# Prefix sums in nine tiles with the carry as a row inside, and three graphs in flight instead of two

**Profiler page.** The page is one execution under the profiler, slowest core; times in us unless marked ns, Lnnn a source line. Parts: engine busy times, 40 slices in busy tenths (PEclk is TensorE's granted clock), DMA queues, the critical chain, the costliest instruction groups (busy, mean ns, idle before and its releaser), DMA issues.

```text
span 2359.0 us, 32149 instructions
## 1 busy us (share of the span) xinstructions
PE 2160.9 (92%) x9456; PEld 1619.9 (69%) x9456; DVE 1400.0 (59%) x2799; ACT 1343.1 (57%) x2172; POOL 606.8 (26%) x799
## 2 busy tenths in 40 slices
PE   4779999898999999999999999999999998999865
PEld 3548677685867768686776858677685867768554
DVE  5327465574756657475665847557584755747455
ACT  1345575646556564656656565665656666465643
POOL 1131403224041331404133140413314041331400
PEclk6889999999999999999999999999999999999987
DMA  4261534525254362525436152543615354261521
GB/s 156 92 204 51 185 122 146 180 95 184 92 177 147 127 198 85 179 98 183 147 124 201 69 181 106 183 152 114 205 69 180 110 174 165 103 214 59 182 72 45
DMA packets 210684, 327.61 MB, mean 139 GB/s; under 512 B 35603, under 2 KB 118291, under 8 KB 210581
## 3 DMA queue, kind: packets, MB, share of 16 engines
q1 hardware_dynamic: 177812, 225.69, 29.3%
q0 software_dynamic: 32768, 100.88, 12.7%
HBM read 175.31 MB, written 151.20 MB: 138 GB/s over the span
## 4 chain that ended last, share of the span: by engine, by line
PE 75%; DMA 12%; issue 4%; DVE 4%; ACT 3%; SPq 1%; POOL 1%; POOLq 0%; ACTq 0%; DVEq 0%
PE ps L713 12%; PE ps L640 10%; PE ps L645 8%; PE ps L662 7%; PE ps L619 5%; PE ps L621 5%; PE ps L620 5%; PE ps L673 4%; DMA got<-sums,split_i 3%; DMA resid<-act_rows 3%; PE ps L703 3%; PE ps L653 2%; DMA sums<-s_out 2%; DMA out_dram<-y 2%; PE ps L582 2%
## 5 line engine op out<-in xcount | busy, mean ns | idle before, releaser
L713 PE MATMUL ps<-h,p 128*128 128x259 f32 x2048 | 463.5, 384 | 6.9 <-ACT p L844 5.0
L713 PEld LDWEIGHTS ps<-h,p 128*128 128x128 f32 x2048 | 389.5, 191 | 84.6 <-issue 23.9
L490 POOL DMA_INDIRECT sorted_rows<-hrow,rank_i x128 | 154.5, 1207 | 939.0 <-DVE rank_i L989 815.7
L1059 DVE SCALAR_TENSOR_TENSOR p<-alpha,key_rest,beta 128x512 f32<-128x512 f32 x256 | 189.0, 749 | 249.5 <-PE ps L713 212.4
L640 PE MATMUL ps<-h_sorted,steps 128*128 128x512 f32 x512 | 253.8, 605 | 13.1 <-POOL steps L508 13.0
L796 ACT ACTIVATE s_out<-ps 128x512 f32<-128x512 f32 x256 | 152.0, 594 | 162.3 <-PE ps L645 153.8
L662 PE MATMUL ps<-post,w_sb 128*128 128x256 f32 x1024 | 234.0, 382 | 1.3 <-DVE post L1019 1.3
L662 PEld LDWEIGHTS ps<-post,w_sb 128*128 128x128 f32 x1024 | 194.9, 191 | 31.4 <-DVE post L1019 4.6
L645 PE MATMUL ps<-s_out,ident 128*128 128x512 f32 x448 | 215.6, 592 | 0.0
L508 POOL TENSOR_SCALAR steps<-tri,e_key 128x128 f32<-128x128 f32 x256 | 110.0, 437 | 400.2 <-PE ps L640 211.5
L619 PE MATMUL ps<-wf_hi,act_hi 128*128 128x512 f32 x512 | 205.9, 402 | 0.0
(11 more groups left out here) (144 smaller groups left out, 3784.0 us busy)
## 6 DMA issues: line engine op xcount, KB each, us to landing
sums<-s_out SPq DMA_DIRECT2D x256, 256.0 KB, 3.1
h_sorted<-sorted_rows SPq DMA_DIRECT2D x64, 513.0 KB, 5.7
act_rows<-act_f SPq DMA_DIRECT2D x128, 256.0 KB, 2.0
resid<-act_rows SPq DMA_DIRECT2D x64, 512.0 KB, 5.7
x_in<-x_dram SPq DMA_DIRECT2D x32, 512.0 KB, 5.2
y<-x_dram SPq DMA_DIRECT2D x32, 512.0 KB, 4.4
out_dram<-y SPq DMA_DIRECT2D x32, 512.0 KB, 5.6
adj_in<-adj_dram SPq DMA_DIRECT2D x8, 512.0 KB, 3.3
```

Source lines behind the costliest of these rows:

```text
L713: last = pe.matmul(ps[:, q, 0:H2 + 1], p[:, n % RING, block_of(q)], h2[:, j, 0:H2 + 1], start=(j == 0), stop=(j == NT - 1))
L1059: dve.scalar_tensor_tensor(p[:, n % RING, :], alpha[:, nodes(h)], key_rest[:, j:j + 1], beta[:, nodes(h)], ALU.add, ALU.max).then_inc(p_to ...
```

**Starting point.**

| what | value |
|---|---|
| time, median of 3 runs | 2353.56 us (2348.65 to 2354.92) |
| the profiled execution's own time | 2360.72 us |
| its span in the trace | 2359.0 us |
| TensorE (PE) matmuls busy | 2160.9 us, 92% |
| VectorE (DVE) busy | 1400.0 us, 59% |
| ScalarE (ACT) busy | 1343.1 us, 57% |
| GpSimd (POOL) busy | 606.8 us, 26% |
| DMA moved | 327.61 MB, mean 139 GB/s |
| chain of work that ended last | PE 75%, DMA 12% |

**Reference program.**

```python
def _gat(inp, adj_mask, W, a):
    h = jnp.matmul(inp, W)
    F_ = h.shape[-1]
    f1 = jnp.matmul(h, a[:F_, 0])
    f2 = jnp.matmul(h, a[F_:, 0])
    e = jax.nn.leaky_relu(f1[:, :, None] + f2[:, None, :], ALPHA)   # ALPHA = 0.2
    if adj_mask is not None:
        e = jnp.where(adj_mask[None, :, :] > 0, e, NEG_INF)
    att = jax.nn.softmax(e, axis=2)
    h_prime = jnp.einsum('bij,bjf->bif', att, h)
    return jax.nn.elu(h_prime)
# one layer; B, N, Fin, H, O = 16, 1024, 256, 512, 256
out = relu(x @ mlp1_w + mlp1_b)
residual = out
out = elu(_gat(relu(out), None, W_fc, a_fc)) + residual
out = relu(out @ mlp2_w + mlp2_b)
residual = out
out = elu(_gat(relu(out), adj, W_hand, a_hand)) + residual
x = layernorm(x + relu(out))          # over features, eps 1e-5
```

**Patch.** The sorted rows are cut in nine tiles of 127 keys, and row 0 of each tile holds the carry. ScalarE copies the edge row of a tile's sums from PSUM into row 0 of the next tile (`cr`), whose triangular matrix has ones for it, so `preC` falls away. All 128 rows of a tile of sums are stored, and the gather index is worked out for tiles of 128. The alpha, beta and position rows are made by one transpose each, copied to SBUF, stored to DRAM and loaded back to all partitions (`abd`, `abl`, `srd`, `srl`). Steps `h` and `preT` share banks 4 and 5, `tr` has bank 6, `mlp2` and `res` bank 7. The residual rows land in `post` and the sum is made there; the elu tile lives in the second half of `got`. All lists are new, and steps reach up to three graphs back.

```diff
-    "PE": ... preT:0:0 preT:1:0 ... preC:2:0 preC:3:0 preT:4:0 den:0:0 preT:5:0 preC:4:0 ... att2:8:1 preT:9:0
+    "PE": ... preT:4:1 srow:0:2 preT:5:1 preT:6:1 mlp1:0:0 preT:7:1 preT:8:1 mlp1:1:0 preT:9:1 preT:10:1 ... preT:17:1
+          mlp1:2:0 mlp1:3:0 abt:0:2 ... att2:0:2 ... att2:15:2 mlp2:0:1 tr:2:1
+    "ACT": ... sev:7:1 cr:7:1 cr:8:1 sev:8:1 relu:1:0 cr:9:1 sev:9:1 sev:10:1 cr:10:1 ... sev:16:1 sev:17:1 ...
...
+KP = 127
+NK = 9
+NP = 2 * NK
...
-        s_out = over("s_out", [4, H], F32, 4)
+        s_out = over("s_out", [6, H], F32, 4)
...
-                        sp.dma_start(h_sorted[:, 2 * n:2 * n + 2, :], sorted_v[:, 2 * n:2 * n + 2, :])\
+                        sp.dma_start(h_sorted[:, n, :], sorted_dram[n * KP:n * KP + P, :])\
...
+                    elif kind == "abl":
+                        hold(ab_stored, T(16, 16, ahead))
+                        hold(p_top, T(16, 0, ahead))
+                        sp.dma_start(alpha_beta[:], row_dram[0:2, :].rearrange("(o s) n -> o (s n)", o=1)
+                                     .to_broadcast([P, 2 * N])).then_inc(ab_loaded, 16)
...
-                    elif kind in ("preT", "preC"):
+                    elif kind == "preT":
                         k, m = tile_sum(n)
-                        acc = ps[:, 4 + n % 3, :]
...
+                        wait(pe, step_ready, T(NP, n + 1, ahead))
+                        if n >= 2:
+                            wait(pe, sums_read, T(NP, n - 1, ahead))
+                            wait(pe, carry_put, T(NP - 2, n - 1, ahead))
+                        pe.matmul(ps[:, 4 + n % 2, :], steps[:, n % 3, :], h_sorted[:, k, 0:H], start=True, stop=True)\
+                          .then_inc(tri_done, 1)
...
+                        pe.transpose(ps[0:NT, 2, 0:P], key_pos[:], ident[:]).then_inc(seen_row_done, 1)
-                    elif kind in ("aspr", "bspr"):
+                    elif kind == "abt":
                         wait(pe, cols_ready, T(1, 1, ahead))
...
-                        for t in range(NT):
-                            last = pe.matmul(ps[:, bank + t // TH, block_of(t % TH)],
-                                             col[:, t:t + 1].to_broadcast([P, P]), ident[:], start=True, stop=True)
-                        last.then_inc(done, 1)
+                        pe.transpose(ps[0:2 * NT, 2, 0:P], ab_cols[:], ident[:]).then_inc(ab_done, 1)
...
+                    elif kind == "cr":
+                        k, _ = tile_sum(n + 2)
+                        wait(act, tri_done, T(NP, 9 if n == 7 else n + 1, ahead))
+                        act.activation(h_sorted[0:1, k, 0:H], ps[0:1, 4 + n % 2, :], ACT.Copy).then_inc(carry_put, 1)
```

More of the change, by code:

```diff
@@ L67 @@
[L67 to L70, removed]
+        v:2:2 comb:5:2 add:2:3 ranki:1:1 v:3:2 add:3:3 var:1:3 comb:6:2 max:4:2 shift:1:3 max:5:2 top:0:1 v:4:2
@@ L71 @@
+        msk:7:2 topm:9:2 topm:10:2 msk:8:2 msk:9:2 topm:11:2 comb:4:1 topm:12:2 rsum:0:2 msk:10:2 msk:11:2 topm:13:2
+        msk:12:2 msk:13:2 ranki:0:0 topm:14:2 add:0:2 topm:15:2 msk:14:2 msk:15:2 add:1:2 var:0:2 v:1:1 rank:4:0
+        shift:0:2 rank:5:0 rank:6:0 max:3:1 rsum:1:2 rank:7:0
         """,
@@ L90, in build @@
     TH = 4
-    assert FI == O and N == NT * P and KH == 4 and KO == 2 and KI == 2 and NB >= 6
+    assert FI == O and NK * KP >= N and N == NT * P and KH == 4 and KO == 2 and KI == 2 and NB >= 6
     HW = H + 1
     H2 = O + 2
-    sorted_dram = nc.dram_tensor("sorted_rows", [N, HW], F32, kind="Internal").ap()
-    sums_dram = nc.dram_tensor("sums", [N + 1, 2 * H], F32, kind="Internal").ap()
-    den_dram = nc.dram_tensor("den", [N, 2], F32, kind="Internal").ap()
+    sorted_dram = nc.dram_tensor("sorted_rows", [NK * KP + 1, HW], F32, kind="Internal").ap()
+    sums_dram = nc.dram_tensor("sums", [NK * P, 2 * H], F32, kind="Internal").ap()
+    row_dram = nc.dram_tensor("rows", [3, N], F32, kind="Internal").ap()
+    den_dram = nc.dram_tensor("den", [NK * P, 2], F32, kind="Internal").ap()
     act_dram = nc.dram_tensor("act1_rows", [NB, H, N], F32, kind="Internal").ap()
@@ L133, in build @@
         tie = sb("tie", [N + 7 * P], BF16, 2)
-        tri = sb("tri", [3 * P], F32, 4)
+        tri = sb("tri", [4 * P], F32, 4)
+        ones_below = sb("ones_below", [1], F32, 4)
+        carry_weight = sb("carry_weight", [NP], F32, 4)
         ident = sb("ident", [P], F32, 4)
-        b1_sb = sb("b1_sb", [KH], F32, 4)
-        b2_sb = sb("b2_sb", [KO], F32, 4)
-        b2_less = sb("b2_less", [KO], F32, 4)
+        small = sb("small", [39], F32, 4)
+        b1_sb = small[:, 0:4]
+        b2_sb = small[:, 4:6]
+        b2_less = small[:, 6:8]
+        add_pair = small[:, 8:10]
+        ones = small[:, 10:12]
+        neg_one = small[:, 12:13]
+        neg_half = small[:, 13:17]
+        top1 = small[:, 17:18]
+        neg_top = small[:, 18:20]
+        low2 = small[:, 20:21]
+        low2_all = small[:, 21:22]
+        lift = small[:, 22:23]
+        rsum2 = small[:, 23:27]
+        var_eps = small[:, 27:31]
+        rstd = small[:, 31:35]
+        shift = small[:, 35:39]
         v1_sb = sb("v1_sb", [KH, 2], F32, 4)
         v1_split = sb("v1_split", [KH, 4], F32R, 4)
[L141 to L144, removed]
         f1 = sb("f1", [NT], F32, 4)
-        top1 = sb("top1", [1], F32, 4)
-        neg_top = sb("neg_top", [2], F32, 4)
         gap = sb("gap", [NT], F32, 4)
         ratio = sb("ratio", [NT], F32, 4)
+        f2_col = sb("f2_col", [NT], F32, 4)
         rank_f = sb("rank_f", [NT], F32, 4)
@@ L155, in build @@
         split_f = sb("split_f", [NT], F32, 4)
[L156 to L159, removed]
+        split_scaled = sb("split_scaled", [NT], I32, 4)
+        split_tile = sb("split_tile", [NT], I32, 4)
+        tile_f = sb("tile_f", [NT], F32, 4)
+        split_row = sb("split_row", [NT], I32, 4)
+        e_key = sb("e_key", [NP], F32, 4)
+        e_sum = sb("e_sum", [NP], F32, 4)
+        den_sb = sb("den_sb", [NK, 2], F32, 4)
         den_got = sb("den_got", [NT, 2], F32, 4)
@@ L189, in build @@
         over.end = area
-        h_sorted = over("h_sorted", [NT, HW], F32, 4)
-        steps = over("steps", [4, P], F32, 4)
-        s_out = over("s_out", [4, H], F32, 4)
+        h_sorted = over("h_sorted", [NK, HW], F32, 4)
+        steps = over("steps", [3, P], F32, 4)
+        s_out = over("s_out", [6, H], F32, 4)
         assert over.end <= sb.end
@@ L203, in build @@
         area = sb.end
-        hrow = sb("hrow", [NT, HW], F32, 4)
+        post = sb("post", [2, KH, 2 * P], F32, 4)
         over = Map()
[L206 to L209, removed]
         over.end = area
@@ L235, in build @@
         got = sb("got", [4, 2 * H], F32, 4)
[L236 to L239, removed]
+        seen_junk = sb("seen_junk", [N], U8, 1)
+        seen_row = sb("seen_row", [N], F32, 4)
+        act2_t = sb("act2_t", [KO, 2, 2 * P], F32, 4)
         act2 = sb("act2", [NT, O], F32, 4)
         h2 = sb("h2", [NT, O + 4], F32, 4)
-        alpha = sb("alpha", [N], F32, 4)
-        beta = sb("beta", [N], F32, 4)
+        alpha_beta = sb("alpha_beta", [2, N], F32, 4)
+        rows_out = sb("rows_out", [P], F32, 4)
         p = sb("p", [RING, BANK], F32, 4)
@@ L268, in build @@
         y_stored = [sem("y_stored0"), sem("y_stored1")]
-        scattered, sorted_loaded = sem("scattered"), sem("sorted_loaded")
-        s_stored = [sem(f"s_stored{i}") for i in range(4)]
+        scattered = [sem(f"scattered{i}") for i in range(4)]
+        sorted_loaded, key_put = sem("sorted_loaded"), sem("key_put")
+        s_stored = [sem(f"s_stored{i}") for i in range(6)]
         den_stored, den_gathered = sem("den_stored"), sem("den_gathered")
+        e_half, carry_put = sem("e_half"), sem("carry_put")
+        ab_done, ab_ready, ab_stored, ab_loaded = sem("ab_done"), sem("ab_ready"), sem("ab_stored"), sem("ab_loaded")
+        seen_row_ready, seen_stored, seen_loaded = sem("seen_row_ready"), sem("seen_stored"), sem("seen_loaded")
         got_loaded = [sem(f"got_loaded{i}") for i in range(4)]
@@ L423, in iteration @@
                         if n == 0:
-                            hold(scattered, T(128, 128, ahead))
-                        sp.dma_start(h_sorted[:, 2 * n:2 * n + 2, :], sorted_v[:, 2 * n:2 * n + 2, :])\
+                            for i in range(4):
+                                hold(scattered[i], T(32, 32, ahead))
+                        sp.dma_start(h_sorted[:, n, :], sorted_dram[n * KP:n * KP + P, :])\
                           .then_inc(sorted_loaded, 16)
@@ L434, in iteration @@
                         if n == 0:
-                            for i in range(4):
-                                hold(got_loaded[i], T(32, 0, ahead))
-                        hold(sums_read, T(16, n + 1, ahead))
-                        sp.dma_start(sums_dram[k * P + m:(k + 1) * P + m, m * H:(m + 1) * H], s_out[:, n % 4, :])\
-                          .then_inc(s_stored[n % 4], 16)
```

(91 more changed lines are left out.)

310 lines of the change are left out of this document (148 added, 162 removed).

**Outcome.** The kernel now needs 2.7% more time.

The changed kernel takes 2417.11 us (2406.13 to 2427.38, 4 runs) beside 2354.24 us for the kernel before, a ratio of 1.0268 with a 95% interval of 1.0244 to 1.0292. It is slower, where 2175 us was forecast. The profiled execution took 2419.89 us, with a span of 2418.2 us.

The account below looks back on a forecast made before the run. TensorE was taken to bound the kernel: 15.3 us less per graph, then 3 us of waiting, gave a 125.5 us period. 2354 - 200 (16 x 12.5) + 20 gave about 2175 us, 8 times in 10 between 2115 and 2240.

Parts of the forecast that it names:

- What the change takes from TensorE comes off the period, as long as the other engines feed it.: TensorE, mid-kernel: carry matmuls (12.0 us) and spreads (5.0) go, two triangular steps add 1.7; 15.3 us less per graph.
- 3 us of waiting per graph: Triangular steps: ScalarE's two copies take 1.17 us against TensorE's 0.86; about ten steps stand with little between them.
- I charge 20 us: Start and end of the kernel: the deeper pipeline lengthens both, with TensorE half idle there; 20 us added once.
- The strongest way to the other side: Triangular steps: serial carry chain, 2.03 us for each of 18 steps, 21 us idle per graph, about 2465 us; slower 0.06.

**Why the prediction was wrong.**

The forecast was 2175 us; the kernel took 2417 us, 2.7% more than before.

**The main cause of the outcome.** The change moved the row of key positions from PSUM to SBUF, so that VectorE's eight masked maxima per graph (step `seen`) read two operands from SBUF, and it lets them run while GpSimd builds the weighted triangular matrices (step `T`) and gathers the denominators of the softmax (step `gden`). While they run, GpSimd's instructions are held off: in the graph looked at, three matrices in a row took 1.27 us each instead of 0.37, and a gather up to 2.00 instead of 1.02. The new list of GpSimd also puts the eight gathers among the last eight matrices; before, only the last matrix stood behind gathers. TensorE has little else to do between the triangular steps in the new order, and waits: 112 us for the matrices in the whole kernel, and 13 in the kernel before, there in a single wait in the first graph (15.6 us of the 112 are that one). With that operand alone put back in PSUM, at the same moment in the graph and with the trip through DRAM kept, the mean matrix fell from 526 to 376 ns, TensorE's wait to 48 us, and the kernel took 2318.7 us: 98 us less, and 1.6% faster than the kernel before. The held-off matrices cost that much only together with the gathers between them: with the gathers moved behind the matrices these still took 533 ns on average, but TensorE waited for them for 26 us only, 15 of it in the first graph.

The page "SBUF — State Buffer" of the Trainium skill, section "Who interferes with whom", has a rule for this: a VectorE instruction with two inputs in SBUF contends with a GpSimd instruction that reads SBUF, and one with at most one such input, outside the two-port modes, doesn't. The trace agrees for the matrices: 0.37 us beside maxima with one operand in SBUF and 1.27 beside those with two.

**"What the change takes from TensorE comes off the period, as long as the other engines feed it."** This is the step that failed, in its condition. The work did go: 1120 matmul instructions fewer. But the prediction looked at ScalarE and VectorE by their busy time, and at GpSimd, 26% busy, not at all. What counted was the order of GpSimd's short list and the time of each instruction in it: eight gathers of 1.0 us and more stand among the last eight matrices, and each matrix feeds a step that TensorE cannot pass. With seven of the eight gathers left out the kernel took 2303.9 us.

**"3 us of waiting per graph", from ScalarE's carry copies.** The prediction charged this for the copies that put a tile's edge row into the next tile. Their price was right: a copy took 574 ns where 579 was taken, and with the gathers moved behind the matrices the waits for ScalarE were 33.6 us in all, 2.1 us per graph. But the term stood for all of TensorE's new waiting, and was too small for that: in the changed kernel the triangular steps wait 8.0 us per graph (128.4 / 16), 7.0 of them for GpSimd (6.0 without the first graph's long wait) and 1.0 for ScalarE.

**No price was put on the clock.** The stretch behind such a wait runs slowly too: after 3.49 us of idleness and two more triangular instructions the granted clock was 0.50, the lower of its two levels (1.2 GHz), and four triangular instructions took 3.79 us instead of 1.72. Over the kernel the mean granted clock fell from 0.948 to 0.904. The period, from one graph to the next in the middle, came out at 142.25 us, where 125.5 was forecast and 138.8 was measured before.

**"I charge 20 us" for the longer start and end of the deeper pipeline** came out near: the two cost about 17 us. They split otherwise than thought, with the first masked attention 60 us later and the end some 43 us shorter.

**The strongest way to the other side**, a carry chain that runs serially in the triangular steps, named the right stretch but not the mechanism: TensorE waited 12.4 us in the whole kernel for carry copies, where 21 us per graph was the price. That its time (2465 us) came within 48 us of the measured one is luck.

**What stays open.** The operand accounts for 98 of the 242 us between forecast and measurement. With it back in PSUM the period is 136.0 us ((2049.95 - 418.32) / 12), still 10.5 above the forecast. Maxima with two operands in SBUF at the moment of the kernel before, when GpSimd was idle, were not tried. With the gathers behind the matrices and the rows spread by TensorE, which takes both the conflict and most of the wait for matrices away, the time was 2345 us at a period of 137.65. TensorE's idle time then stands in several places (51 us before the triangular steps, 49 us before the first attention's `h`), and no run here isolates the next one. Moving the gathers alone brought only 39 us; new waits for steps of VectorE came up, 59 us for the low part of x (the kernel splits x in a high and a low part) and 55 instead of 18 for the columns of alpha and beta. Moving the first layer's steps ahead of the gathered sums cost 64 us. The orders tried here each removed one wait and brought up others.

**What to carry to other kernels.**

When work leaves the engine that bounds a kernel, check each of its remaining suppliers in that stretch, the least busy one too: read its list in order, with the duration of every instruction that stands between two that feed the bounding engine. When a change moves an operand from PSUM to SBUF, look at what GpSimd does while the VectorE instruction runs. Two instructions with the same form and another duration in the timeline are the sign; a mean over all hides it (526 against 437 ns here, while some took 0.37 us and others 1.27). The kernel before had the sign already: one matrix of 1.30 us beside steps of VectorE that read two tiles in SBUF.

**What the runs showed of the hardware.**

- GpSimd's short tensor instructions took about as long as the VectorE instruction with two operands in SBUF that ran beside them: 3.81 us for three matrices under maxima of 1.23 to 1.27 us, and 0.37 to 0.39 us each with one operand of the maxima in PSUM.
- Indirect gathers of a few bytes a row were stretched as well, from 1.02 us to 1.91 and 2.00 (one under the maxima took 1.05); their mean was 1300 ns, and 1012 with the operand in PSUM.
- It cost VectorE too: the maxima took 1312 ns on average with both operands in SBUF, single ones 1.49 us, and 1222 ns with one in PSUM.
